# Scan products in 32x64 tiles, half of each x row set copied by ScalarE, and hats stored from ScalarE's queue

### Which function is being tuned?

```python
def deform(x):                                    # second block
    om = conv3x3(x, w_off) + b_off                # 18 offsets and 9 mask values at each pixel
    py, px = om[:, 0:18:2] + grid_y, om[:, 1:18:2] + grid_x
    sampled = bilinear(x, py, px) * sigmoid(om[:, 18:])
    return relu(batch_norm(einsum('bckhw,ock->bohw', sampled, w_dcn) + b_dcn))

def scan1d(seq):                                  # last block, four times: lr, rl, tb, bt
    y = depthwise_conv1d(seq, dw_w, width=5) + dw_b
    return y * sigmoid(seq @ g_w.T + g_b)

def last(x):
    y = depthwise_conv3x3(layer_norm(x))
    o = scan1d(rows of y) + flipped scan1d(flipped rows) + the same two along columns
    x = x + fuse_w @ o + fuse_b
    a, g = split(ff1_w @ layer_norm(x) + ff1_b)
    return x + ff2_w @ (a * sigmoid(g)) + ff2_b
```

### What does the change do?

- The x rows of a tap are fetched for 64 partitions alone (128 KB instead of 256), and ScalarE copies them to the other 64 (`dup`, 72 copies). VectorE's product waits for that copy too. The order of source pixels over the partitions changes with it (`RUN`), and the y rows come in two DMAs of 64 partitions each.
- A scan's 20 products of 64 rows by 128 columns become 40 of 32 rows by 64 columns. Gates and scans are one step of TensorE that takes four PSUM banks at once.
- The 24 puts are issued from ScalarE's queue.
- The results are written into `x_in` and stored from there. All five plans are written anew, and so are the counts of idle products (`hot`, `warm`).

The plans are left out of the diff.

```diff
 HALF_ROWS = H // HALVES
+RUN = HALF_ROWS // 2
...
-POOL_TAPS = ()
-M_BANKS, P_BANKS = 3, 2
+M_BANKS = 3
+Q = P // 4
...
-HOT = {1: 3, 2: 15, 3: 8, 4: 9, 5: 12, 6: 8}
-WARM = {1: 5, 2: 3, 3: 3, 4: 2, 5: 3}
+HOT = {1: 15, 2: 5, 3: 11, 4: 9, 5: 10, 6: 4, 7: 10, 8: 8}
+WARM = {1: 5, 2: 3, 3: 3, 4: 2, 5: 3, 6: 2}
...
+        quad = bank("quad", 4)
+        banks |= {f"p{i}": quad[:, 1024 * i:1024 * (i + 1)] for i in range(2)}
...
-            def put(g):
-                def step(n):
-                    sp.wait_ge(ev(f"hats_ok{g}"), n)
-                    sp.dma_start(rows[n - 1, g, :, :], hats[n % 2][g][0:ROWS, :]).then_inc(rows_out[n % 2][g], 16)
-                return step
-
             def get(k):
                 def step(n):
                     g, t = divmod(k, OF_GROUP)
@@ -335,19 +330,19 @@
                         sp.wait_ge(rows_out[n % 2][g], 16 * ((n + 1) // 2))
                     wait_past(sp, ev("smp_mm"), tap(n, k) - RING)
                     i, a = slot(n, k), 2 * H * t
-                    sp.dma_start(wt[i][:, :, :].rearrange("p h q -> p (h q)"),
-                                 rows[n - 1, g, a:a + H, :].rearrange("(y h) q -> y (h q)", h=HALVES).unsqueeze(0)
-                                 .to_broadcast([W, HALF_ROWS, HALVES * 2 * PIX])).then_inc(slot_in[i], 16)
-                    sp.dma_start(xe[i][:, :], rows[n - 1, g, a + H:a + 2 * H, :].unsqueeze(1)
-                                 .to_broadcast([W, HALF_ROWS, 2 * PIX])).then_inc(slot_in[i], 16)
+                    sp.dma_start(xe[i][0:C, :], rows[n - 1, g, a + H:a + 2 * H, :].unsqueeze(1)
+                                 .to_broadcast([W, RUN, 2 * PIX])).then_inc(slot_x[i], 16)
+                    for j in range(2):
+                        sp.dma_start(wt[i][C * j:C * (j + 1), :, :].rearrange("p h q -> p (h q)"),
+                                     rows[n - 1, g, a + H // 2 * j:a + H // 2 * (j + 1), :].rearrange("(y h) q -> y (h q)", h=HALVES)
+                                     .unsqueeze(0).to_broadcast([W, RUN, HALVES * 2 * PIX])).then_inc(slot_in[i], 16)
                 return step
 
             def store(n):
                 sp.wait_ge(ev("y_out_ok"), n)
-                sp.dma_start(out[n - 1, :, :], y_out[n % 2][:, :]).then_inc(stored[n % 2], 16)
+                sp.dma_start(out[n - 1, :, :], x_in[n - 1][:, :]).then_inc(stored[n % 2], 16)
...
-            def gate(n):
+            def gate_scan(n):
                 pe.wait_ge(ev("y_ok"), n)
-                turn(pe, S, "gate", n)
-                pair = held("gate", n)
-                for d in range(2):
-                    a = AT["gate_w"][0] + P * d
+                turn(pe, S, "gs", n)
+                for s in range(2):
+                    a = AT["gate_w"][0] + P * s
                     for b in range(2):
                         r = slice(C * b, C * (b + 1))
-                        mm = nc.tensor.matmul(pair[:, 512 * b + PIX * d:512 * b + PIX * (d + 1)], par_sb[r, a:a + P],
-                                              y_pad[r, 2:2 + H, 2:2 + W], start=True, stop=True)
-                mm.then_inc(ev("gate_mm"), 1)
-
-            def scan(n):
-                pe.wait_ge(ev("y_ok"), n)
-                turn(pe, S, "scan", n)
-                pair = held("scan", n)
-                for d in range(2):
-                    for j in range(KS):
-                        a = AT["scan_w"][0] + P * (KS * d + j)
-                        for b in range(2):
-                            r = slice(C * b, C * (b + 1))
+                        at = 512 * (2 * b + s) + PIX
+                        nc.tensor.matmul(quad[:, at:at + PIX], par_sb[r, a:a + P], y_pad[r, 2:2 + H, 2:2 + W],
+                                         start=True, stop=True)
+                for j in range(KS):
+                    for i in range(4):
+                        r = slice(Q * i, Q * (i + 1))
+                        for d in range(2):
+                            a = AT["scan_w"][0] + C * (KS * d + j)
                             rows = y_pad[r, 2:2 + H, j:j + W] if d == 0 else y_pad[r, j:j + H, 2:2 + W]
-                            mm = nc.tensor.matmul(pair[:, 512 * b + PIX * d:512 * b + PIX * (d + 1)],
-                                                  par_sb[r, a:a + P], rows, start=(j == 0), stop=(j == KS - 1))
+                            mm = nc.tensor.matmul(quad[columns_of(d), 512 * i:512 * i + PIX], par_sb[r, a:a + C], rows,
+                                                  start=(j == 0), stop=(j == KS - 1))
                 mm.then_inc(ev("scan_mm"), 1)
...
+            def put(g):
+                def step(n):
+                    act.wait_ge(ev(f"hats_ok{g}"), n)
+                    nc.scalar.dma_start(rows[n - 1, g, :, :], hats[n % 2][g][0:ROWS, :]).then_inc(rows_out[n % 2][g], 16)
+                return step
+
...
+            def dup(k):
+                def step(n):
+                    i = slot(n, k)
+                    act.wait_ge(slot_x[i], filled(n, k) // 2)
+                    nc.scalar.activation(xe[i][C:P, :], xe[i][0:C, :], ACT.Copy).then_inc(ev("dup_ok"), 1)
+                return step
+
...
@@ -861,6 +864,7 @@
                 def step(n):
                     i = slot(n, k)
                     dve.wait_ge(slot_in[i], filled(n, k))
+                    dve.wait_ge(ev("dup_ok"), tap(n, k))
                     nc.vector.tensor_tensor(wt[i][:, :, :], wt[i][:, :, :],
                                             xe[i][:, :].unsqueeze(1).to_broadcast([P, HALVES, 2 * PIX]), ALU.mult)\
                         .then_inc(ev("wt_ok"), 1)
...
             def out_step(n):
                 dve.wait_ge(ev("out_mm"), n)
-                wait_past(dve, stored[n % 2], 16 * ((n - 1) // 2))
-                nc.vector.scalar_tensor_tensor(out=y_out[n % 2][:, :], in0=held("ff2", n)[:, 0:PIX], scalar=col("ff2_b"),
+                nc.vector.scalar_tensor_tensor(out=x_in[n - 1][:, :], in0=held("ff2", n)[:, 0:PIX], scalar=col("ff2_b"),
                                                in1=x4[n % 2][:, :], op0=ALU.add, op1=ALU.add)\
                     .then_inc(ev("y_out_ok"), 1)
...
                 nc.gpsimd.tensor_copy(x1[n % 2][:, :, :, :], x1_pad[n % 2][:, 1:1 + H, 1:1 + W]
-                                      .rearrange("p (h y) x -> p h x y", h=HALVES)).then_inc(ev("x1_ok"), 1)
+                                      .rearrange("p (g y) x -> p g x y", y=RUN)).then_inc(ev("x1_ok"), 1)
...
-    diagonal = np.zeros((C, 2, KS, 2, C), f)
     ch = np.arange(C)
-
-    diagonal[ch, :, :, :, ch] = taps.reshape(2, 2, KS, C).transpose(3, 0, 2, 1)
+    diagonal = np.zeros((C, 2, KS, 2, Q), f)
+    diagonal[ch, :, :, :, ch % Q] = taps.reshape(2, 2, KS, C).transpose(3, 0, 2, 1)
```

More of the change, by code:

```diff
@@ L73 @@
[L73 to L76, removed]
+        tr1.1@m1 tr2.1@m2 x1.2@m0 mix.3@m1 off.2@m0 wx0.2@p1 off_t.2@m0 wx1.2@p0 wx2.2@p1 x1.3@m1 attn.4@m2 qk.5@m0
@@ new lines @@
+        off.3@m1 wx1.3@p1 tr0.2@m1 tr1.2@m2 tr2.2@m0 off_t.3@m1 wx0.3@p0 at.4@m2 warm.6 attn.5@m0 qk.6@m1 s0.1 s1.1
+        attn.6@m1 mix.4@m2 qk.7@m0 s2.1 tr0.3@m2 s3.1 tr1.3@m2 tr2.3@m0 x1.4@m1 at.5@m2 s4.1 at.6@m0 off.4@m1 mix.5@m0
+        s5.1 off_t.4@m1 x1.5@m0 mix.6@m2 x1.6@m2 attn.7@m1 s6.1 off.5@m0 s7.1 s8.1 tr0.4@m0 tr1.4@m2 s0.2 wx2.3@p1
+        wx1.4@p0 s1.2 qk2.1@m2 v2.1@m0 wx0.4@p1 tr2.4@m2 s2.2 off_t.5@m1 off.6@m2 s3.2 at.7@m1 qk.8@m0 s4.2 off_t.6@m1
+        mix.7@m2 s5.2 tr0.5@m2 s6.2 tr1.5@m2 tr2.5@m0 x1.7@m2 attn.8@m1 s7.2 off.7@m2 s8.2 off_t.7@m2 qk2.2@m1 s0.3
@@ new lines @@
+        logit.1@p0 v2.2@m1 s1.3 logit.2@p1 tr0.6@m1 s2.3 tr1.6@m2 wx2.4@p0 tr2.6@m0 s3.3 wx0.5@p0 wx1.5@p1 et0.1@m1
+        et1.1@m2 s4.3 s5.3 av.1@m2 s6.3 et0.2@m2 et1.2@m0 at.8@m1 av.2@m0 s7.3 tr0.7@m1 s8.3 tr1.7@m0 tr2.7@m1 qk2.3@m2
+        wx2.5@p0 v2.3@m2 s0.4 gs.1@p0+p1 s1.4 s2.4 s3.4 mix.8@m0 logit.3@p0 s4.4 wx0.6@p1 fuse.1@m0 x1.8@m1 s5.4
+        et0.3@m0 wx1.6@p0 s6.4 et1.3@m0 s7.4 av.3@m0 s8.4 off.8@m1 ff.1@p1 s0.5 s1.5 gs.2@p0+p1 ff2.1@m1 qk2.4@m0 s2.5
+        s3.5 v2.4@m1 wx2.6@p1 wx0.7@p0 fuse.2@m0 logit.4@p1 s4.5 off_t.8@m0 s5.5 s6.5 wx1.7@p1 et0.4@m1 et1.4@m0 s7.5
@@ new lines @@
+        av.4@m0 s8.5 s0.6 v2.5@m0 s1.6 qk2.5@m1 gs.3@p0+p1 s2.6 s3.6 s4.6 tr0.8@m1 tr1.8@m0 logit.5@p1 ff.2@p0 fuse.3@m1
+        tr2.8@m2 wx1.8@p0 s5.6 ff2.2@m1 wx0.8@p1 et0.5@m1 et1.5@m0 s6.6 s7.6 av.5@m0 s8.6 ff.3@p0 s0.7 s1.7 s2.7
+        gs.4@p0+p1 ff2.3@m0 s3.7 qk2.6@m1 s4.7 s5.7 v2.6@m0 wx2.7@p1 s6.7 fuse.4@m0 gs.5@p0+p1 s7.7 s8.7 logit.6@p0
+        wx2.8@p1 fuse.5@m0 s0.8 qk2.7@m1 s1.8 ff.4@p1 et0.6@m0 logit.7@p0 et1.6@m1 s2.8 s3.8 av.6@m1 ff.5@p1 ff2.4@m0
+        s4.8 v2.7@m1 et0.7@m2 s5.8 s6.8 s7.8 ff2.5@m2 s8.8 et1.7@m1 qk2.8@m2 av.7@m1 v2.8@m0 logit.8@p0 hot.1 et0.8@m1
@@ L77 @@
+        gs.6@p0+p1 et1.8@m1 hot.2 av.8@m1 gs.7@p0+p1 fuse.6@m1 hot.3 fuse.7@m1 ff.6@p1 hot.4 gs.8@p0+p1 ff2.6@m1 hot.5
+        ff.7@p0 fuse.8@m1 hot.6 ff2.7@m1 hot.7 ff.8@p0 hot.8 ff2.8@m1
     """,
@@ new lines @@
```

(109 more changed lines are left out.)

70 lines of the change are left out of this document (14 added, 56 removed), and 2 rows, old and new, of the table DONE.

### What does the profiler show before the change?

One profiled execution on the slowest core, in us unless ns is written; L12 is line 12 of the kernel. 1 busy time (PEld: TensorE's weight loads), 2 busy tenths in 40 slices (PEclk: granted clock), 3 DMA queues, 4 the chain that ended last, 5 costly groups with the idle time before them and its releaser, 6 DMA issues.

```text
span 300.2 us, 6330 instructions
## 1 busy us (share of the span) xinstructions
PE 264.2 (88%) x2438; PEld 181.2 (60%) x2438; DVE 206.7 (69%) x353; ACT 138.3 (46%) x319; POOL 50.6 (17%) x99
## 2 busy tenths in 40 slices
PE   7899979897769996999898997997897999898984
PEld 3677647565545674776565764775674675575642
DVE  4544757934777878688779895967997587555331
ACT  2375423543348533544636635725625551652312
POOL 1401001000000033004652033006006005003010
PEclk9999999999999999799999999999999799799999
DMA  7608999999999999999999999999999910000000
GB/s 223 226 0 229 252 255 256 299 251 245 254 278 272 262 326 313 319 293 284 283 293 303 290 320 315 304 305 321 293 293 272 268 56 0 0 20 0 20 0 17
DMA packets 26332, 66.13 MB, mean 220 GB/s; under 512 B 3008, under 2 KB 5312, under 8 KB 26176
## 3 DMA queue, kind: packets, MB, share of 16 engines
q1 hardware_dynamic: 26304, 65.75, 78.6%
HBM read 59.97 MB, written 5.77 MB: 219 GB/s over the span
## 4 chain that ended last, share of the span: by engine, by line
PE 44%; DMA 14%; POOL 10%; SPq 10%; DVE 9%; ACT 7%; issue 5%; ACTq 0%; POOLq 0%; DVEq 0%
PE ps_p L590 12%; DMA sb_xe<-hat_rows 12%; PE ps_cv L502 8%; SPq L341 4%; SPq L338 4%; PE ps_p L576 3%; PE ps_p L612 3%; POOL sb_sc L1011 3%; POOL sb_sc L1009 3%; PE ps_p L487 2%; POOL sb_sc L1013 2%; PE ps_p L541 2%; PE ps_m L516 2%; POOL sb_sc L1015 2%; PE ps_m L564 2%
## 5 line engine op out<-in xcount | busy, mean ns | idle before, releaser
L864 DVE TENSOR_TENSOR sb_wt<-sb_wt,sb_xe 128x1024 f32<-128x1024 f32 x72 | 86.9, 1225 | 23.2 <-DMA sb_xe<-hat_rows 23.2
L502 PE MATMUL ps_cv<-sb_wt,sb_w_x 128*64 128x256 f32 x576 | 73.3, 386 | 12.0 <-DVE sb_wt L864 11.6
L502 PEld LDWEIGHTS ps_cv<-sb_wt,sb_w_x 128*64 128x64 f32 x576 | 38.7, 137 | 36.7 <-DVE sb_wt L864 12.0
L590 PE MATMUL ps_p<-sb_y_pad,sb_par 64*128 64x256 f32 x320 | 37.2, 382 | 0.9 <-ACT sb_gates L769 0.9
L590 PEld LDWEIGHTS ps_p<-sb_y_pad,sb_par 64*128 64x128 f32 x320 | 31.2, 186 | 6.4 <-issue 2.6
L906 DVE SCALAR_TENSOR_TENSOR sb_dw_acc<-sb_z_pad,sb_par,sb_dw_acc 128x256 f32<-128x256 f32 x56 | 23.1, 480 | 12.6 <-ACT sb_dw_acc L760 12.6
L1006 POOL TENSOR_SCALAR sb_sc<-sb_mv 128x1 f32<-128x1 f32 x16 | 3.2, 200 | 142.8 <-DVE sb_mv L900 90.4
L708 ACT ACTIVATE sb_w_x<-ps_p 128x1024 f32<-128x1024 f32 (+1 forms) x24 | 19.1, 809 | 7.5 <-PE ps_p L487 7.5
L487 PE MATMUL ps_p<-sb_par,sb_x 64*128 64x256 f32 (+1 forms) x192 | 22.4, 358 | 0.0
L999 POOL COPY sb_x<-sb_x_pad 128x256 f32<-128x256 f32 x8 | 7.4, 923 | 87.9 <-PE ps_p L487 55.1
L755 ACT ACTIVATE sb_z_pad<-sb_x,sb_sc 128x256 f32<-128x256 f32 x8 | 4.8, 606 | 31.2 <-POOL sb_sc L1015 31.2
(11 more groups left out here) (108 smaller groups left out, 412.6 us busy)
## 6 DMA issues: line engine op xcount, KB each, us to landing
sb_wt<-hat_rows SPq DMA_DIRECT2D x72, 512.0 KB, 11.9
sb_xe<-hat_rows SPq DMA_DIRECT2D x72, 256.0 KB, 13.3
hat_rows<-sb_hats SPq DMA_DIRECT2D x24, 192.0 KB, 14.3
sb_par<-in_par SPq DMA_DIRECT2D x1, 1519.5 KB, 8.0
sb_x_in<-in_x SPq DMA_DIRECT2D x8, 128.0 KB, 7.1
out_y<-sb_y_out SPq DMA_DIRECT2D x8, 128.0 KB, 5.7
...
```

Source lines behind the costliest of these rows:

```text
L502: mm = nc.tensor.matmul(cv[C * b:C * (b + 1), 0:PIX], w_x[n % 2][:, b, h, k, :], wt[slot(n, k)][:, h, PIX * b:PIX * (b + 1)], start=(k == ...
L590: mm = nc.tensor.matmul(pair[:, 512 * b + PIX * d:512 * b + PIX * (d + 1)], par_sb[r, a:a + P], rows, start=(j == 0), stop=(j == KS - 1))
L864: nc.vector.tensor_tensor(wt[i][:, :, :], wt[i][:, :, :], xe[i][:, :].unsqueeze(1).to_broadcast([P, HALVES, 2 * PIX]), ALU.mult)\
```

### How long did it take before?

| what | before |
|---|---|
| device time, median of 3 (lowest to highest) | 300.13 us (297.58 to 308.24) |
| the profiled execution | 302.69 us, span 300.2 us |
| mean granted TensorE clock | 0.983 |
| busy PE / PEld / DVE / ACT / POOL | 264.2 / 181.2 / 206.7 / 138.3 / 50.6 us |
| moved by DMA | 66.13 MB, mean 220 GB/s |
| DMA engines busy | over 90% from slice 5 to slice 31 of 40 (of 7.5 us each) |

### What was predicted before the run?

The prediction took DMA and TensorE to bound the kernel together up to about 245 us, then TensorE's chain of products, evictions and layer norms. Its sum was 300 - 24 - 7 + 4 = 273 us, range 261 to 290.

### Faster or slower?

The kernel now needs 6.2% less time.

The kernel takes 279.81 us (median of 4 runs, 279.21 to 282.63), 0.938 of the time before (95% interval 0.925 to 0.951). The ratio leaves out two slower runs before (304.93 and 308.24 us), so it isn't 279.81 to the median of 300.13. The profiled execution took 282.63 us, its span is 280.8 us.

What follows compares the result with a forecast made beforehand.

Steps and rivals of the forecast that it cites:

- DMA and TensorE bind together until the last gets: Up to about 245 us, full DMA engines (304 GB/s) and TensorE (busy 47.07 of 50 us) bound the kernel together.
- The scans give back half of TensorE's 37.2 us, 18.6: On TensorE, eight small scan tiles overlapping more than two large ones save 2.3 us a pair, 18.6 us in all.
- 72 copies cost ScalarE about 43 us, and it has room: ScalarE gains 72 copies, about 43 us; busy 26.37 of 50 us, it has room, but copies can hold up evictions.
- The strongest way to the other side: ScalarE, waiting for x rows, starves TensorE while 64-partition transfers land no sooner: about 308 us; slower was given 0.07.
- Of 31 us of DMA time, 24 count: In the saturated stretch, 9.4 MB less at 304 GB/s is 31 us; 24 counted, TensorE being nearly as full.
- In the tail, three scans give back 7 us and 4 us of work slide in: After the last gets, three shorter scans save 7 us, and 4 us go to work sliding into the tail.
- the term for the work that slides in: In the tail, an estimated 4 us added to the time for work that slides into it.
- The pace of 25 us a pair: From 150 to 200 us before the change, a pair takes about 25 us, 23.5 of them TensorE's.
- the 21.2 forecast: After the change, TensorE needs 21.2 us a pair while gets run, and the DMA about 21.

### Why was the prediction right in its direction and too high in its gain?

The forecast was 273 us and the kernel took 279.81: faster, by less than forecast. Below, the stretch runs from TensorE's first sampling product to its last, and the tail from there to the end.

The main cause: the DMA and TensorE held the kernel together, and the change relieved both. Undoing the scan tiles alone gives 295.5 us, fetching the x rows for all partitions again gives 293.1, and the kernel as changed takes 279.8. The two losses, 15.7 and 13.3 us, add up to 29 us, more than the whole gain of 20 us (300.1 to 279.8): each part is worth its full price only when the other is there. With both undone the median was 299.7 us, so the new plans and the puts from ScalarE's queue show no gain of their own that stands clear of the spread of those runs (293.2 to 310.4).

Point by point:

- *DMA and TensorE bind together until the last gets.* Right, by the two runs above. With the x rows fetched for all partitions again, SyncE waited only 7.3 us for free slots and VectorE 19.2 us for DMA; with the change as it stands SyncE waits 44.8 us for slots.
- *The scans give back half of TensorE's 37.2 us, 18.6.* It was 16.8: they take 20.4 us. Their weight loads fell from 31.2 to 14.0 us, so these did overlap. The Trainium skill, TensorEngine Tiling (Array Packing), section "Tiling Modes", lists eight tiles in the 32x64 mode and says that different tiles can load weights and multiply in parallel. By that rule the scan should shorten, and the trace agrees, as it takes TensorE 2.5 us where it took 4.65.
- *72 copies cost ScalarE about 43 us, and it has room.* It was 44.8 us, 627 ns a copy. The sum has no term for what they cost the kernel, and that stays open: with the copies left out (so that half of the sampling weights are zero) it took 279.5 us, but this run sets the uncopied halves to zero on VectorE first, which held TensorE's first product back by 4.9 us, so up to about 5 us can be theirs (an estimate from that delay). The strongest way to the other side, ScalarE holding up TensorE, did not come: VectorE's products waited 11.5 us for copies, less than the 23.2 us for x rows before, and an x transfer to 64 partitions landed in 9.7 us (median) where one to 128 took 13.3.
- *Of 31 us of DMA time, 24 count.* The last sampling product did start 23.6 us earlier, but bytes and tiles won only half of that. With both undone and the new plans kept, it already started 11.6 us earlier (in an execution of 301.0 us; the fastest took 293.2), a lead that was there by 150 us; bytes and tiles then took 12.0 us more (242.8 to 230.8). As their gain, the 24 was twice too high, and that the end of the stretch came as forecast was luck. The 31 us assumed that the rate holds, 304 GB/s. With the gets alone, the full x rows went at 261 GB/s and the halved ones at 241, by which the bytes are worth about 21 us (an estimate: 72 taps of 768 KB and of 640 KB at these rates). And they can't all be had: after the change the DMA doesn't set the time. A run that fetched the x rows for the first pair only (wrong weights for the others) cut the DMA share of the stretch from 0.99 to 0.79 and took 279.3 us.
- *In the tail, three scans give back 7 us and 4 us of work slide in.* Here the sum went wrong, by the term for the work that slides in: it was sized at 4 us, and with both parts undone the tail was 10.6 us longer than before (56.4 against 45.8). TensorE had 12.8 us more to do in it: 4.8 for a third pair's scan (before, only two lay behind the last sampling product), 5.1 for idle products, the rest for other steps of these pairs. Whether the idle products lengthen the tail was not tried. Bytes and tiles shortened it by 6.4 us (to 50.0), about the 7 foreseen. A tail of 3 us less was forecast and it became 4.2 us more; that is 7.2 of the 7.6 us by which the forecast gain of 27 exceeds the 19.4 us between the two spans.

The pace of 25 us a pair was read from 150 to 200 us, with TensorE busy 47.07 of 50, and that window doesn't stand for the stretch. Before, a pair took 222.6/8 = 27.8 us over the stretch, 24.8 of them TensorE's. In the window itself no pace was won: TensorE sampled 19 taps in it before and 18 after. The change is ahead by 150 us, with 40 taps sampled instead of 33. After the change TensorE needs 174.55/8 = 21.8 us a pair, near the 21.2 forecast, but a pair takes 193.1/8 = 24.1: it is busy 90% of the stretch, as before (89%), not 100. What the other tenth waits for is spread over many short waits (the largest are 4.4 us for sampling weights and 3.8 us for ScalarE's transposed softmax), and was not taken apart. VectorE is busy 161.19 of the 193.10 us, and no run gave it less to do.

A DMA share near 1 was misleading. It stood at 0.99 over the stretch after the change, and yet 8.3 MB less changed nothing. The Trainium skill, Perfetto Trace Analysis, section "Identifying the Most-Contended Engine", advises against occupancy for the DMA, since 16 engines make it misleading. The run that fetched the x rows for the first pair only agrees: its share of 0.79 came with the same 279.3 us.
